# Last pair in its own PSUM banks, another order of the drain, gathers straight into the residual

## The diff under test

- The gathers write the table rows, with the rank columns, into rows of `Hres` that are now 272 wide, where the sum is formed in place. The buffer `G`, the copy of the ids and the wait for the previous pair are gone. The first two pairs are gathered back to back, and every later pair two steps ahead, at the start of GpSimd's step.
- The last pair has banks of its own for its output, its values and its gates. The last step and the drain have another order on TensorE, ScalarE and VectorE; the output products of the pair before are transposed and projected later, and three warming matmuls are gone.
- The two square roots of the last norm are made on ScalarE, as a logarithm and an exponential, in place of two operations on GpSimd. ScalarE loads two more function tables by hand in the drain.
- The steps and the experts of TensorE, and the steps of GpSimd, are written out in place of loops.

```diff
--- before.py
+++ after.py
@@ -239,8 +237,15 @@
 
             return isinstance(j, int) and j == NP - 1
 
+
         def gate_bank(j, t):
-            return bank[t] if late(j) else g_ps[t]
+            return bank[5 + t] if late(j) else g_ps[t]
+
+        def o_bank(j, t):
+            return bank[t] if late(j) else o_ps[t]
+
+        def v_bank(j, t):
+            return bank[7] if late(j) and t else v_ps
 
         def of(t, first, pair):
 
...
@@ -404,23 +409,18 @@
             pool.wait_ge(consts, 9)
             pool.wait_ge(ids_done, 3)
 
-            for t in range(2):
-                nc.gpsimd.indirect_dma_start(
-                    open_G[:, t, :], None, table,
-                    bass.IndirectOffsetOnAxis(ap=ids_ok[:, t:t + 1], axis=0)).then_inc(open_gathered[t], 16)
-
             def gather(j):
-                if on(j):
+                if j > 1:
                     for t in range(2):
-                        need(pool, gathered[t], 16 * (j - 1))
-                    nc.gpsimd.tensor_copy(ids_now[:, :], ids_ok[:, bass.ds(j * 2, 2)]).then_inc(ids_sel, 1)
-                    if not isinstance(j, int) or j > 1:
-                        pool.wait_ge(h_done, j)
-                    wait_apart(pool, ids_sel, j, pool_passed)
-                    for t in range(2):
-                        nc.gpsimd.indirect_dma_start(
-                            G[:, t, :], None, table,
-                            bass.IndirectOffsetOnAxis(ap=ids_now[:, t:t + 1], axis=0)).then_inc(gathered[t], 16)
+                        pool.wait_ge(gathered[t], 16 * (j - 1))
+                for t in range(2):
+                    nc.gpsimd.indirect_dma_start(
+                        Hres[:, 2 * j + t, :], None, table,
+                        bass.IndirectOffsetOnAxis(ap=ids_ok[:, 2 * j + t:2 * j + t + 1], axis=0)).then_inc(
+                            of(j, open_gathered[t], gathered[t]), 16)
+
+            gather(0)
+            gather(1)
 
             def split_first(c):
 
...
@@ -456,35 +462,19 @@
                     pool.wait_ge(veps_done, j)
                     need(pool, xn_done, j)
                     nc.gpsimd.tensor_tensor(rstd[:, :], veps[:, :], minus_half[:, 0:2], ALU.pow).then_inc(rstd_done, 1)
-                    if not on(i - 1):
-                        gather(j + 1)
                 if on(i - 1):
                     j = i - 1
                     for t in range(2):
                         head_scales(j, t)
-                    if on(i + 1):
-                        gather(i + 2)
                 if first_chunk(i):
                     split_first(i - 2)
 
-            gather(1)
-
-            for i in range(3):
-                step(i)
-            with pool.Fori(3, NP - 2) as i:
-                step(i)
-            for i in (NP - 2, NP - 1):
+            for i in range(NP):
                 step(i)
 
             for t in range(2):
                 head_scales(NP - 1, t)
             second_rstd(NP - 2)
-            for t in range(2):
-                wait_apart(pool, closing["mv"], t + 1, pool_passed)
-                nc.gpsimd.tensor_scalar(veps[:, t:t + 1], mv[:, t, 1:2], 1.0, EPS, ALU.mult, ALU.add).then_inc(closing["veps"], 1)
-                pool.wait_ge(closing["veps"], t + 1)
-                nc.gpsimd.tensor_tensor(rstd[:, t:t + 1], veps[:, t:t + 1], minus_half[:, 0:1], ALU.pow).then_inc(closing["rstd"], 1)
-
 
             def expert(e, s):
                 for c in range(FC):
...
@@ -521,17 +511,20 @@
             def square(j, t):
                 act.wait_ge(pv_done, 2 * j + t + 1)
                 need(act, ss_done, 2 * j + t)
-                nc.scalar.activation(sq[:, :], o_ps[t][:, :], ACT.Square).then_inc(sq_done, 1)
+                nc.scalar.activation(sq[:, :], o_bank(j, t)[:, :], ACT.Square).then_inc(sq_done, 1)
 
             def o_high(j, t):
                 act.wait_ge(ot_done, 2 * j + t + 1)
-                need(act, wo_done, j)
-                copy(o_hi[:, t, :, :].rearrange("p h n -> p (h n)"), o_ps[t][:, :]).then_inc(ohi_done, 1)
+                if late(j) and t == 0:
+                    act.wait_ge(closing["half_wo"], 1)
+                else:
+                    need(act, wo_done, j)
...
@@ -550,6 +543,13 @@
                 nc.scalar.activation(lsig[:, :], lsig[:, :], ACT.Exp, scale=-1.0).then_inc(exp_done, 1)
                 act.wait_ge(exp_done, j + 1)
                 nc.scalar.activation(lsig[:, :], lsig[:, :], ACT.Ln, bias=1.0).then_inc(ln_done, 1)
+
+            def decays(j):
+                act.wait_ge(cum_done, j + 1)
+                need(act, qg_done, j)
+                nc.scalar.activation(e_pos[:, :, :].rearrange("p k n -> p (k n)"), cum_ps[:, :], ACT.Exp).then_inc(epos_done, 1)
+                need(act, kg_done, j)
+                nc.scalar.activation(e_neg[:, :, :].rearrange("p k n -> p (k n)"), cum_ps[:, :], ACT.Exp, scale=-1.0).then_inc(eneg_done, 1)
...
@@ -609,52 +609,55 @@
                     table_set(TABLE_LN_EXP)
                 if late(fw):
                     log_sigmoid(fw)
+                    square(bk, 0)
+                    v_copy(fw, 0)
+                    x2_high(cc)
+                    decays(fw)
+                    square(bk, 1)
+                    table_set(TABLE_SILU)
+                    v_copy(fw, 1)
+                    return
                 if on(bk):
                     square(bk, 0)
                 if on(cc):
                     x2_high(cc)
-                if on(fw) and not late(fw):
-                    log_sigmoid(fw)
+                log_sigmoid(fw)
                 if on(bk):
                     square(bk, 1)
-                if on(fw):
-                    v_copy(fw, 0)
-                if on(bk) and not late(fw):
+                v_copy(fw, 0)
+                if on(bk):
                     o_high(bk, 0)
-                if on(fw):
-                    j = fw
-                    act.wait_ge(cum_done, j + 1)
-                    need(act, qg_done, j)
-                    nc.scalar.activation(e_pos[:, :, :].rearrange("p k n -> p (k n)"), cum_ps[:, :], ACT.Exp).then_inc(epos_done, 1)
-                    need(act, kg_done, j)
-                    nc.scalar.activation(e_neg[:, :, :].rearrange("p k n -> p (k n)"), cum_ps[:, :], ACT.Exp, scale=-1.0).then_inc(eneg_done, 1)
-                if late(fw):
-                    v_copy(fw, 1)
-                    o_high(bk, 0)
-                    table_set(TABLE_SILU)
-                else:
-                    table_set(TABLE_SILU)
-                    silu(fw, 0)
-                    v_copy(fw, 1)
-                    silu(fw, 1)
-                    if on(bk):
-                        o_high(bk, 1)
+                decays(fw)
+                table_set(TABLE_SILU)
+                silu(fw, 0)
+                v_copy(fw, 1)
+                silu(fw, 1)
+                if on(bk):
+                    o_high(bk, 1)
 
             steps(act, step)
 
 
             L, M = NP - 1, NP - 2
-            o_high(M, 1)
+            o_high(M, 0)
             square(L, 0)
             square(L, 1)
             silu(L, 0)
+            o_high(M, 1)
             silu(L, 1)
+            table_set(TABLE_LN_EXP)
             o_high(L, 0)
             o_high(L, 1)
+            for t in range(2):
+                act.wait_ge(closing["mv"], t + 1)
+                nc.scalar.activation(log_v[:, t:t + 1], mv[:, t, 1:2], ACT.Ln, bias=eps_sb[:, 0:1]).then_inc(closing["log"], 1)
+                act.wait_ge(closing["log"], t + 1)
+                nc.scalar.activation(rstd[:, t:t + 1], log_v[:, t:t + 1], ACT.Exp, scale=-0.5).then_inc(closing["rstd"], 1)
             x2_high(M)
             for t in range(2):
                 act.wait_ge(closing["xt2"], t + 1)
                 copy(half(x2_view(x2_hi, L), t), half(xt2_src(close_xt2[t]), t)).then_inc(closing["x2hi"], 1)
+            table_set(TABLE_SILU)
 
             def w13_high(e, s, c):
 
...
@@ -906,37 +916,32 @@
 
                 if late(fw):
                     log_sigmoid(fw)
+                    sums(bk, 0)
+                    gated_qk(fw)
+                    sums(bk, 1)
+                    gated(bk, 0)
+                    first_w2_low(cc)
+                    return
                 if on(bk):
                     sums(bk, 0)
                 if on(cc):
                     x2_low(cc)
-                if late(fw):
+                log_sigmoid(fw)
+                if on(bk):
+                    gated(bk, 0)
                     sums(bk, 1)
...
@@ -953,19 +958,22 @@
 
             L, M = NP - 1, NP - 2
             mask_scores(L)
-            o_low(M, 1)
+            o_low(M, 0)
+            x2_low(M - 1)
+            gated(M, 1)
             sums(L, 0)
             sums(L, 1)
             gated(L, 0)
+            o_low(M, 1)
             gated(L, 1)
+            o_low(L, 0)
             second_residual(M)
-            o_low(L, 0)
             o_low(L, 1)
             second_norm(M)
 
             def close_h2(t):
```

(167 more changed lines are left out.)

16 lines of the change are left out of this document (7 added, 9 removed).

## What the kernel has to compute

```python
def reference(x, ...):
    h = base_weight.T[x] + einsum('bsr,re->bse', lora_A[x], lora_B)
    h = h + attention(_layernorm(h), ...)
    h = h + experts(_layernorm(h), w1, w3, w2)
    return h

def attention(x, ...):
    q, k, v = x @ Wq, x @ Wk, x @ Wv
    gk = log_sigmoid(x @ gk_w1 @ gk_w2 + gk_b2) / 16
    # 4 heads, chunks of 64; bi is the running sum of gk in a chunk
    def step(Hst, inp):
        qi, ki, vi, bi = inp
        qg, kg = qi * exp(bi) * scale, ki * exp(-bi)
        o = qg @ Hst + (qg @ kg.T * causal) @ vi
        return exp(b_last).T * Hst + (ki * exp(b_last - bi)).T @ vi, o
    o_n = o / sqrt(mean(o * o) + EPS) * g_norm_w
    g = x @ Wg
    return (o_n * g * sigmoid(g)) @ Wo

def experts(x, w1, w3, w2):
    # each of the 8 experts has 16 positions of every sequence
    return (silu(x @ w1) * (x @ w3)) @ w2
```

## The kernel as it stood

| measure | before |
|---|---|
| median of 3 runs | 271.16 us (270.92 to 272.79) |
| profiled execution: its time, its span | 272.9 us, 270.8 us |
| granted clock of TensorE, mean | 1.00 |
| busy: TensorE (matmul) | 256.4 us, 95% |
| busy: VectorE | 213.0 us, 79% |
| busy: ScalarE | 175.2 us, 65% |
| busy: GpSimd | 113.1 us, 42% |
| mean DMA rate | 107 GB/s |

### Its profile

The page is one execution under the profiler, slowest core; times in us unless marked ns, Lnnn a source line. Parts: engine busy times, 40 slices in busy tenths (PEclk is TensorE's granted clock), DMA queues, the critical chain, the costliest instruction groups (busy, mean ns, idle before and its releaser), DMA issues. The chain is left out here.

```text
span 270.8 us, 6206 instructions
## 1 busy us (share of the span) xinstructions
PE 256.4 (95%) x1996; PEld 238.3 (88%) x1996; DVE 213.0 (79%) x458; ACT 175.2 (65%) x366; POOL 113.1 (42%) x143
## 2 busy tenths in 40 slices
PE   6569899999999999999999999999999999999994
PEld 6467788988979989889889789999999999999993
DVE  4647767887887778878876968489998989999963
ACT  4356757575875875676758731577786677768651
POOL 4403135145253453361511433276665765675500
PEclk9999999999999999999999999999999999999999
DMA  4558641102102102021001001694558393850211
GB/s 130 92 190 353 185 191 36 45 2 42 41 1 41 39 16 47 16 41 39 0 0 41 0 2 45 211 325 121 185 224 297 130 367 106 322 177 18 79 39 39
DMA packets 11522, 28.96 MB, mean 107 GB/s; under 512 B 1392, under 2 KB 6000, under 8 KB 11504
## 3 DMA queue, kind: packets, MB, share of 16 engines
q1 hardware_dynamic: 10736, 26.51, 28.4%
q0 software_dynamic: 768, 2.23, 4.8%
HBM read 24.54 MB, written 4.19 MB: 106 GB/s over the span
## 5 line engine op out<-in xcount | busy, mean ns | idle before, releaser
L494 POOL TENSOR_TENSOR e_lo<-raw,e_hi 128x512 fp32r<-128x512 f32 (+1 forms) x42 | 52.6, 1258 | 33.2 <-ACT e_hi L505 32.5
L1041 PE MATMUL bank<-x_hi,e_hi 128*128 (+1 forms) x176 | 49.2, 280 | 0.0
L1043 PE MATMUL bank<-x_hi,e_lo 128*128 (+1 forms) x176 | 48.9, 278 | 0.0
L1042 PE MATMUL bank<-x_lo,e_hi 128*128 (+1 forms) x176 | 48.9, 278 | 0.0
L505 ACT ACTIVATE e_hi<-raw 128x512 fp32r<-128x512 f32 (+2 forms) x96 | 46.9, 494 | 0.1
L505 ACT ACTIVATE o_hi<-og 128x256 fp32r<-128x256 f32 (+1 forms) x48 | 20.1, 419 | 23.3 <-DVE og L1011 23.1
L1041 PEld LDWEIGHTS bank<-x_hi,e_hi 128*128 128x128 f32 x176 | 33.1, 188 | 0.0
L1042 PEld LDWEIGHTS bank<-x_lo,e_hi 128*128 128x128 f32 x176 | 33.1, 188 | 0.0
L1043 PEld LDWEIGHTS bank<-x_hi,e_lo 128*128 128x128 f32 x176 | 33.0, 188 | 0.0
L1019 DVE TENSOR_TENSOR o_lo<-og,o_hi 128x256 fp32r<-128x256 f32 x40 | 28.7, 718 | 4.9 <-ACT o_hi L505 2.4
L990 DVE TENSOR_TENSOR e_lo<-raw,e_hi 128x256 fp32r<-128x256 f32 x42 | 32.3, 768 | 0.0
(11 more groups left out here) (128 smaller groups left out, 695.8 us busy)
## 6 DMA issues: line engine op xcount, KB each, us to landing
raw<-w SPq DMA_DIRECT2D x16, 768.0 KB, 5.3
raw<-w SPq DMA_DIRECT2D x8, 640.0 KB, 5.5
scratch<-Hres SPq DMA_DIRECT2D x16, 128.0 KB
sg<-scratch SPq DMA_DIRECT2D x8, 256.0 KB, 4.8
out<-v_sb SPq DMA_DIRECT2D x8, 256.0 KB, 4.4
raw<-w_attn SPq DMA_DIRECT2D x2, 512.0 KB, 6.7
raw<-w_attn SPq DMA_DIRECT2D x1, 528.0 KB, 3.8
raw<-w_o SPq DMA_DIRECT2D x1, 512.0 KB, 4.1
```

The source lines that it names most:

```text
L494: nc.gpsimd.tensor_tensor(e_lo[:, a:a + n], raw[1 - s][:, a:a + n], e_hi[:, a:a + n].bitcast(f32), ALU.subtract).then_inc(w13_lo_done, 1)
L1041: mm(out, wh, xh, start=k == 0, stop=False)
L1042: mm(out, wh, xl, start=False, stop=False)
L1043: last = mm(out, wl, xh, start=False, stop=k == n - 1)
```

## On the chip

Run time went down by 0.84%.

| measure | before | after |
|---|---|---|
| median of 20 runs each, side by side | 272.62 us | 270.06 us |
| ratio, 95% interval | | 0.9916 (0.9897 to 0.9934) |
| profiled execution: its time, its span | 272.9 us, 270.8 us | 271.62 us, 269.9 us |
| median span of the 20 runs | not listed there | 268.3 us |

The kernel is faster by 0.84% (1 - 0.9916), about 2.3 us, inside the range that was given. The 271.16 us of the page before is the median of the first three of these 20 runs of the kernel before; over all 20 it is 272.62 us. The profiled execution shows only 0.9 us of the gain (270.8 - 269.9), because it is not a typical one of the kernel after: two of its 20 runs took over 271.5 us, and this is one of them. So the parts of the span are compared here, and not its sum.

The account below looks back on a forecast made before the run. TensorE, busy for 95% of the span, was taken to bound the kernel. The opening's 0.9 + 0.7 = 1.6 us, with no gain from the drain or written-out code, gave 271.16 - 1.6 = 269.5 us, range 267.3 to 271.6 us.

Parts of the forecast that it names:

- The opening: Start of the kernel: waits of the rank transposes for gathered rows should go, gaining 0.9 + 0.7 = 1.6 us.
- The term of the first wait: Opening, first term: of the 1.90 us wait for the next pair's gathered rows, 0.9 us counted as gain.
- The second wait: Opening, second term: one pair later, rank transposes wait 0.69 us for gathered rows; counted as 0.7 us gain.
- The drain: End of the kernel: taken as no gain, -1.4 + 1.0 + 0.4 us.
- A wait of 0.54 us and 0.83 us of warming matmuls: Drain: the last scores' wait and three warming matmuls disappear, counted as -1.4 us.
- where 1 us had been guessed: Drain: TensorE has to wait for VectorE's mask ahead of the last values, about 1 us lost.
- where 0.4 us more had been put: Drain: the 0.4 us in its sum; the norm of the pair before now comes behind the last aggregate.
- The roots on ScalarE: End of the drain: they attack the 0.72 us for which the last norm waits for GpSimd.
- "I count nothing": TensorE's code written out: its step looks alike in the loop and out of it, so no gain counted.

## Looking back

### Why the prediction was right, and which of its terms were not

**The main cause of the measured outcome is one gather, the second pair's, which is issued 1.1 to 1.6 us earlier.** In the kernel before, GpSimd first copies the pair's row numbers, and its two gathers go out at 9.03 and 10.31 us, among the two loads of weights, at 9.70 and 10.12 us. They land by 17.4 us, and TensorE stands for 1.90 us. In the kernel after they go out at 7.39 and 9.24 us, and TensorE does not wait for them. With the copy and its wait alone put back into the changed kernel, the time was 271.87 us, just that of the kernel before beside it. With that copy and its wait alone left out of the kernel before, the time fell from 271.87 to 270.9 us and the median span from 269.5 to 268.5 us. The gathers with the written-out steps, without the new drain, took 269.97 us, the whole change 269.94 us. The two single edits do not add up to one sum: put in alone, the early gather gives 1.0 us of the 2.2 us by which the medians differed on one chip (272.1 to 269.94 us), and taken away it costs all of the gain, since the span then went 0.65 us above that of the kernel before. Where that excess comes from stays open.

**The forecast of the time held, in part by luck.** 269.5 us had been given, 1.6 us less than 271.16; 270.06 us was measured, with 2.3 us less by the ratio. The kernel before took 272.62 us in the median of 20 runs, 1.5 us more than the three runs from which the forecast started, so the time came out closer than the gain did. The opening was right as the place. On the chip where all parts ran side by side, the median span fell by 1.7 us (269.9 to 268.2) for the 1.6 us that had been counted there. That this sum came out is luck in part, too: its first term was too small and its second too big.

**The term of the first wait was mis-sized for a usual execution.** The prediction counted only 0.9 us of the 1.90 us as gain. ScalarE copies the rank columns, once TensorE has transposed them, only behind the value weights, whose landing, near 15.8 us, it took as fixed. That landing moves: with the new gathers ScalarE began with the weights at 14.30 us without a wait in a usual execution (span 268.3 us), and at 15.35 and 16.50 us in two longer ones (268.8 and 269.9 us). TensorE's running sums of the gates, whose low-rank input goes through the same copy, came at 22.09 us in the first of them and at 23.70 us in the last, which is why the first profile after showed only 0.9 us of gain. In the kernel before they came at 24.10 us, in an execution whose span of 270.8 us is 0.9 us above the median; with the new drain alone, where the opening is the old one and the span was 270.0 us, the wait was 1.45 us and they came at 23.60 us. So between usual executions about 1.5 us is won (23.60 - 22.09), and not 0.9 us.

The gathers land earlier by more than they are issued earlier. In the four traces in which they go out at 7.3 to 7.4 and 9.1 to 9.4 us, the rows were there by 14.3 to 15.6 us; in the four with the copy, issued at 8.9 to 9.0 and 10.2 to 10.3 us, by 16.9 to 17.4 us. That the loads of weights, issued at 9.4 to 10.2 us in all eight, hold the later gathers up is argued from this order; no run moved the loads alone. The Trainium skill, page "Trainium Kernel Development and Optimization", section "Key Constraints", says that transfers from the SyncE, ScalarE and GpSimd queues run on the same 16 DMA engines and interleave. The trace of the kernel before agrees: its gathers into the old buffer take 3.7 us to land in the median and 7.0 us at most, and the pair beside those loads 6.3 us in the median.

**The second wait was mis-sized too.** One pair later TensorE waited 0.69 us for gathered rows, and all of it had been counted. From the scores of the second step to its first rank-row matmul (the first product with `wr`) it took 1.99 us before (28.92 to 30.91) and 1.61 us after (28.53 to 30.14), so 0.38 us were won; now VectorE's low part of the tokens, 29.39 to 30.08 us, ends the wait.

**The drain was forecast as no gain, and that is what it is.** Alone, it took 272.06 us against 272.1 us. Its stretch, from the first rank-row matmul of the last step to the first expert matmul, is 30.35 us before and 30.26 us after. A wait of 0.54 us and 0.83 us of warming matmuls went; waits of 0.26 and 0.87 us for VectorE came behind the scores, where 1 us had been guessed, and the norm of the pair before, now behind the last aggregate, keeps TensorE for 0.61 us instead of 0.17 us, where 0.4 us more had been put. The roots on ScalarE freed the last norm of its 0.72 us on GpSimd, and that norm was not what ended last.

**"I count nothing" for the written-out code was right in the span and wrong outside it.** Taken from first rank-row matmul to first rank-row matmul, TensorE's three looped steps are 18.59 us each in the trace before; they are 18.50 to 18.54 us with its code alone written out, and 18.75, 18.56 and 18.56 us in the whole change. But what a run's time has beyond its span fell from a median of 2.33 us to 1.74 us. The early issue of the gather is not what does this: it is 1.73 us with the late gather put back into the changed kernel, and 2.47 us with the early gather alone in the kernel before. With only TensorE written out it is 2.09 us. So 0.6 of the 2.2 us between the two medians (272.1 and 269.94 us) lie there. GpSimd's written-out steps are the likely rest beyond TensorE's, but that is not shown: they were not tried alone, nor apart from the gathers' new place in the residual's rows, and what happens in that time the profile does not show.

### What to carry to other kernels

A gather that is issued a microsecond earlier can land two or three earlier, here where it went out ahead of large loads; look for small copies and waits of the issuing engine in front of it before changing buffers. When a wait is removed, do not hold the landing of the next transfer fixed: read it from several executions, and ask first whether the traced execution is a usual one. When many parts are changed at once, put the smallest one back alone; here one copy undid the gain of the whole change.

### What the runs showed of the hardware that was not expected

TensorE's wait for the second pair's rows, from about 15.5 us on, costs more than its length in some executions. In two of the four traces with that wait (1.93 and 1.67 us) the granted clock then fell to 0.50, the lower of its two levels, for some 3 us, and the matmuls from the rank transposes to the low-rank sum took 4.37 us in the first of them, where the kernel before, at full clock, took 3.05 us. In the other two (1.90 and 1.45 us) it stayed at 1.00; the traces without the wait show no such fall there. Of all executions on record with their clock, those of kernels with the wait (the kernel before, TensorE written out, the new drain alone and the late gather) have a mean clock of 0.994 or less in 9 of 82 cases, eight of them with spans of 271.3 to 271.9 us. For the kernels without it (the whole change, the gathers alone and the early gather) it is 1 of 44. The Trainium skill, page "TensorE: Matmul & The Clock Gate", section "What's actually happening", says that a gate sets the array's clock by how busy it has been lately; these traces agree in that the fall comes behind idle time. That it does not come every time is what the runs add.

The time outside the span scatters, from 2.04 to 3.21 us in the kernel before, and no longer (2.03 to 2.15 us) with TensorE's code written out. A comparison by spans alone would have missed a quarter of the gain (0.6 of 2.2 us).
